# Ordering the routing of the first batches ahead of layer work where attention ends

**Trace summary.** How to read it: one execution, slowest core, us unless ns; L and a number is a source line. 1 busy time by engine, 2 the same in 40 slices (tenths; PEclk the granted TensorE clock), 3 DMA queues, 4 the chain that set the end, 5 groups by cost and what they waited for, 6 DMA issues and landing times.

```text
span 597.6 us, 16414 instructions
## 1 busy us (share of the span) xinstructions
PE 499.1 (84%) x4578; PEld 397.0 (66%) x4579; DVE 443.7 (74%) x1503; ACT 329.8 (55%) x757; POOL 395.8 (66%) x633
## 2 busy tenths in 40 slices
PE   3479999999999989878778852389889999999894
PEld 0146666666666666667656651288779989889783
DVE  5886888888888865778798889647665666666684
ACT  1246888788878965654555541356555656444200
POOL 6466666766676541367777777777777777777760
PEclk9977999999999997989988985589999999999898
DMA  7999900000000000531111115566655545545946
GB/s 206 291 312 277 277 2 1 0 0 0 0 0 2 3 1 2 158 106 61 60 56 60 55 60 174 149 171 182 171 167 139 141 131 147 147 132 143 412 167 211
DMA packets 84226, 71.34 MB, mean 119 GB/s; under 512 B 9944, under 2 KB 77752, under 8 KB 84168
## 3 DMA queue, kind: packets, MB, share of 16 engines
q1 hardware_dynamic: 66312, 48.04, 29.1%
q0 software_dynamic: 8192, 17.84, 8.1%
q10 hardware_dynamic: 9664, 4.79, 2.7%
HBM read 41.12 MB, written 32.65 MB: 123 GB/s over the span
## 4 chain that ended last, share of the span: by engine, by line
PE 42%; DVE 21%; issue 14%; SPq 8%; DVEq 5%; ACT 4%; DMA 4%; POOL 1%; ACTq 0%; POOLq 0%
PE PS L1134 8%; PE PS L1156 6%; SPq L482 5%; PE PS L1199 4%; PE PS L1211 4%; PE PS L1108 3%; DVE yidx L1974 3%; PE PS L1137 3%; PE PS L1161 2%; SPq L468 2%; DVEq L375 2%; PE PS L1185 2%; DVE YQ L1972 2%; ACT hid L865 2%; PE PS L1117 2%
## 5 line engine op out<-in xcount | busy, mean ns | idle before, releaser
L790 POOL DMA_INDIRECT ys<-YQ,yidx x128 | 123.2, 963 | 39.1 <-issue 34.2
L1553 DVE TENSOR_TENSOR L<-PS,BIAS 128x768 f32<-128x768 f32 x128 | 116.4, 950 | 31.3 <-PE PS L1137 28.7
L774 POOL DMA_INDIRECT xs<-YQ,posi x112 | 108.3, 967 | 44.4 <-issue 39.9
L838 ACT ACTIVATE PR<-L 128x768 f32<-128x768 f32 x128 | 105.4, 841 | 39.7 <-DVE L L1553 35.1
L1972 DVE SCALAR_TENSOR_TENSOR YQ<-PS,tag,YQ 128x128 f32 x192 | 67.2, 350 | 57.7 <-DVE yidx L1974 35.2
L1403 PE MATMUL PS<-BIAS,V 128*128 x384 | 76.5, 344 | 5.0 <-issue 2.9
L1403 PEld LDWEIGHTS PS<-BIAS,V 128*128 128x128 f32 x384 | 63.2, 195 | 13.4 <-issue 13.4
L1134 PE MATMUL PS<-YQ 32*128 32x256 f32 x512 | 62.5, 438 | 4.7 <-DVE L L1553 3.7
L1012 ACT ACTIVATE L<-PS 128x384 f32<-128x384 f32 x48 | 23.6, 491 | 71.9 <-PE PS L1403 67.6
L1134 PEld LDWEIGHTS PS<-YQ 32*128 32x128 f32 x512 | 30.2, 187 | 21.7 <-issue 15.5
L1211 PE MATMUL PS<-w2s,hid 128*128 128x128 f32 x256 | 34.1, 289 | 12.3 <-ACT hid L865 12.3
(11 more groups left out here) (324 smaller groups left out, 1130.8 us busy)
## 6 DMA issues: line engine op xcount, KB each, us to landing
PR<-xs SPq DMA_DIRECT2D x192, 72.0 KB
xs<-pad_row SPq DMA_DIRECT2D x1, 4608.0 KB, 24.8
xs<-pad_row SPq DMA_DIRECT2D x57, 72.0 KB, 20.4
YQ<-ys SPq DMA_DIRECT2D x8, 512.0 KB, 8.3
dist_rep<-dist_row SPq DMA_DIRECT2D x4, 768.0 KB, 7.8
X<-in_x ACTq DMA_DIRECT2D x4, 512.0 KB, 6.3
BIAS<-dist_rep SPq DMA_DIRECT2D x4, 512.0 KB, 7.2
gates<-mod_rows SPq DMA_DIRECT2D x2, 1024.0 KB, 9.5
```

Source lines behind the costliest of these rows:

```text
L774: pool.indirect_dma_start(out=xs, out_offset=bass.IndirectOffsetOnAxis(ap=posi[j][:, t * TOPK + k:t * TOPK + k + 1], axis=0), in_=ROWS[j][ ...
L790: pool.indirect_dma_start(out=ys, out_offset=bass.IndirectOffsetOnAxis(ap=yidx[:, n:n + 1], axis=0), in_=YQ[:, n * D:(n + 1) * D], in_offs ...
L838: act.activation(PR[u % 4][:, :], L[u % 2][:, :], ACT.Exp).then_inc(s["exp_done"], 1)
L1553: return dve.tensor_tensor(L[u % 2][:, :].rearrange("p (j w) -> p j w", j=2), PS[:, at:at + 2, 0:HW], BIAS[:, u, :].rearrange("p (j w) -> ...
```

**Starting point.**

| what | value |
|---|---|
| time, median | 595.48 us |
| the profiled execution | 599.7 us, span 597.6 us |
| PE busy | 499.1 us (84%) |
| DVE busy | 443.7 us (74%) |
| POOL busy | 395.8 us (66%) |
| ACT busy | 329.8 us (55%) |
| POOL scatters (L774) | 108.3 us busy in 112 records, 44.4 us idle before them |
| POOL result stores (L790) | 123.2 us busy in 128, 39.1 us idle before them |

**Task.**

```python
h = _layernorm(x) * (1 + ca) + sa
x = x + ga * attn(h)          # attention; y = y @ Wo + h; relu(rms(y) @ W1) @ W2 + y
h = _layernorm(x) * (1 + cb) + sb
scores = sigmoid(h @ gate_w.T)                   # 32 experts
_, topk_ids = top_k(scores + e_bias, 4)
topk_w = scores[topk_ids] / sum
out = sum over the 4: (silu(h @ w1) * (h @ w3) * topk_w) @ w2
x = x + gb * out
```

**Change tried.** Only the order of existing work is changed, on three engines. In the last attention batch, ScalarE applies the modulation of batch 0 before unit 6's exponentials and its tanh before unit 7's, and TensorE computes batch 0's scores before the third product group instead of after it. After attention the routing steps of batches 1, 2 and 3 stand earlier among the layer products of 2 to 5; batch 1's normalized rows are transposed in bank 0 instead of bank 4. On VectorE, batch 1 is picked and placed before the last attention rows are finished (`y_rows`) and before the first root group there, batch 2 before the second, and batch 5 before the root group of its turn.

```diff
@@ -921,6 +921,9 @@
                 context(b, 0)
                 if not first:
                     yn_T(b - 1)
+                if left == 0:
+                    act.wait_ge(s["h_kept"], NB)
+                    modulated(0, 0)
                 exp(b, 6)
                 if left >= 3:
                     make_hT(b + 3, 1 - par)
@@ -929,8 +932,7 @@
                     act.wait_ge(s["qn_done"], NB + 1 - left)
                     m_evac(2 - left, 2 - left, CTX)
                 else:
-                    act.wait_ge(s["h_kept"], NB)
-                    modulated(0, 0)
+                    scored(0, 0)
                 exp(b, 7)
                 if left in (2, 3):
                     for i in range(2):
@@ -974,26 +976,26 @@
                 for i, batch in enumerate(rows):
                     scored(*batch)
                     copies(*batch, ROW_BANKS[i])
-            scored(0, 0)
             m_evac(2, 2)
             copies(0, 0)
             context(NB - 1, 1)
             normal(1, 1, 1)
             relu(2, 2)
+            modulated(1, 1, 0)
             yn_T(NB - 1)
+            scored(1, 1)
+            m_evac(3, 3)
+            copies(1, 1)
+            relu(3, 3)
             act.activation(LM, zero[:, :].to_broadcast([P, UW]), ACT.Copy)
-            m_evac(3, 3)
-            routed(1, 1)
-            relu(3, 3)
-            copies(1, 1)
             normal(2, 2, 2)
             (p4, p5) = pairs[2]
             m_evac(*p4)
+            modulated(2, 2)
+            scored(2, 2)
             for b, n in pairs[2]:
                 y_squares(b, dust[n % 2])
-            modulated(2, 2)
             relu(*p4)
-            scored(2, 2)
             copies(2, 2)
             m_evac(*p5)
             normal(3, 3, 3)
@@ -1272,13 +1274,13 @@
                     y_out(b - 1)
                 if left >= 1:
                     pair(b + 1, 1 - par, 0)
+                if left == 0:
+                    scores(0, 0)
                 products(b, par, 2)
                 if left == 2:
                     pe.wait_ge(s["w1_scaled"], 1)
                 if left in (1, 2):
                     hidden(2 - left, 2 - left, PRE)
-                if left == 0:
-                    scores(0, 0)
 
             h_T(0, 0)
             qkv(0, 0)
@@ -1337,45 +1339,45 @@
                     hidden(*products[0])
                     m_transposes(*products[1])
                     mlp_out(*products[0])
-                if places and places[1][0] == 3:
+                if places and places[1][0] in (3, 5):
                     ranks(*places[1])
                 if products:
                     hidden(*products[1])
                     mlp_out(*products[1])
                 for i, (b, n) in enumerate(rows):
                     row_transposes(b, n, b - 1, ROW_BANKS[i])
-                if places and places[1][0] > 3:
+                if places and places[1][0] > 5:
                     ranks(*places[1])
                 for i, batch in enumerate(rows):
                     scores(*batch, ROW_BANKS[i])
             pe.wait_ge(s["l_ready"], NB * UNITS + 1)
             m_transposes(2, 2)
             products(NB - 1, 1, 3)
+            pe.wait_ge(s["yt_ready"], 2 * NB - 1)
+            ranks(0, 0)
             pe.wait_ge(s["l_ready"], NB * UNITS + 2)
             hidden(2, 2)
-            pe.wait_ge(s["yt_ready"], 2 * NB - 1)
-            ranks(0, 0)
+            row_transposes(1, 1, 0, 0)
             pe.wait_ge(s["r_th"], 1)
             pe.wait_ge(s["h2_copies"], 1)
             ctx_T(NB - 1)
             mlp_out(2, 2)
+            yn_T(NB - 1)
+            scores(1, 1)
             m_transposes(3, 3)
-            yn_T(NB - 1)
+            y_out(NB - 1)
             hidden(3, 3)
-            y_out(NB - 1)
-            row_transposes(1, 1, 1)
-            scores(1, 1)
+            ranks(1, 1)
             mlp_out(3, 3)
-            ranks(1, 1)
             (p4, p5) = pairs[2]
             m_transposes(*p4)
-            hidden(*p4)
             row_transposes(2, 2, 2)
             scores(2, 2)
+            hidden(*p4)
             m_transposes(*p5)
             mlp_out(*p4)
+            ranks(2, 2)
             hidden(*p5)
-            ranks(2, 2)
             row_transposes(3, 3, 3)
             scores(3, 3)
             mlp_out(*p5)
@@ -1906,7 +1908,7 @@
 
             def turn(products, rows, places, nxt, k):
                 for i in range(2):
-                    if places and i == 0:
+                    if places and i == 0 and places[0][0] > 2:
                         pick(*places[0])
                         place(*places[0])
                         if at_first_part(places):
@@ -1930,11 +1932,13 @@
             place(0, 0)
             normalize(NB - 1)
             mlp_out(2, 2, 0)
+            pick(1, 1)
+            place(1, 1)
             y_rows(NB - 1)
             group_stats(2, 0, TPB)
-            pick(1, 1)
-            place(1, 1)
             mlp_out(3, 3, 1)
+            pick(2, 2)
+            place(2, 2)
             group_stats(3, TPB, TPB, pairs[2])
             all_turns(dve, turn, entered=True)
```

**Estimate beforehand.** The prediction took GpSimd's single queue of 256 indirect transfers as the bound. Of at most 1.2 + 2.65 + 0.31 = 4.2 us (591.3 us), it expected about 1.6 us to be kept: 593.9 us, range 591.0 to 597.0.

**After the run.** Change in run time: +1.4%.

The changed kernel takes 604.05 us (median of 4, 602.87 to 607.18) beside 595.39 us for the kernel before: a ratio of 1.0137, 95% interval [1.0093, 1.0181]. It is slower by 8.7 us. The profiled execution is the slowest of the four: 607.18 us, with a span of 605.2 us.

A forecast was written before the change was run, and what follows sets the result against it.

The forecast's parts named there:

- GpSimd's single file of transfers sets the time: From the end of attention on, GpSimd's 256 indirect transfers, 1.26 us each, bound the kernel; starving this queue once moves the end.
- The first scatter 1.2 us earlier: At the queue's start, batch 0: VectorE waited 2.62 us for the tanh; moving it earlier brings the first scatter 1.2 us forward.
- The 2.65 us that the queue starved ahead of batch 1 should go: Ahead of batch 1's scatters: computing its positions before the last attention rows removes 2.65 us of idle time beyond the usual 0.30.
- the 4.2 us that the prediction took as the most to be won: Upper limit of the gain at GpSimd's queue: 1.2 (first scatter) + 2.65 (batch 1) + 0.31 (batch 5), giving 591.3 us.
- The cost of the reordering: In the later batches: layer products 4 and 5 behind two more batches' routing may use up batch 4's margin, reducing the 4.2 us.
- a margin of 1 us, not 4: At batch 4: positions there at about 294.85 us, the queue coming for them at 295.87, so about 1 us to spare.
- about 1.6 us: The part of the 4.2 us gain that the queue was expected to keep after the later batches' delays.
- The slower way I named: After attention: layer products slip over 3 us behind the routing, batches 4 to 7 starve the queue, about 598 us; chance 0.10.
- Batch 0's part: In the last attention batch: its tanh no longer behind the last exponentials, expected to start the first scatter 1.2 us earlier.

**Why the prediction was wrong.**

The prediction was 593.9 us (591.0 to 597.0), with a 0.10 chance of slower; measured were 604.05 us beside 595.39. The main cause of the loss is the new place of batch 2's routing. Its pick (the choice of 4 experts for each token) and place (the row numbers, for which it needs TensorE's ranks) on VectorE stand ahead of the second root group, the step that normalizes batch 3, on which batch 3's routing and, through TensorE's order, the layer product of batch 5 depend. With batch 2's part alone put back, the changed kernel took 596.37 us (ratio 1.0004 [0.9971, 1.0037]), 7.9 us less by the ratios, and that part alone in the kernel before made it 602.12 us (1.0085 [1.0054, 1.0116]), 5.1 us more. With VectorE's steps for batch 2 and the ranks alone put back, and its scores kept early, it took 597.20 us (1.0038 [1.0005, 1.0072]). Of the 7.9 us, 5.2 also went when TensorE computed batch 2's ranks one product earlier and VectorE's order stayed as changed.

- **GpSimd's single file of transfers sets the time: right for the kernel before and the changed one.** The loss shows up as starving, idle time of GpSimd's queue of scatters beyond its usual 0.30 us, ahead of batches 2 (4.20 us) and 3 (7.89 us); the transfers themselves kept their 0.96 us each, and after the scatters the stores ran on with 0.30 us between them. From the first scatter to the last store's start it took 326.9 us before and 338.0 after, 11.1 us more, for 11.7 us more starving. With batch 2's ranks one product earlier, the chain that ended last no longer ran through the stores at its end but through TensorE and VectorE, so the queue was not alone in setting the time there.
- **The first scatter 1.2 us earlier, because VectorE waited for batch 0's tanh: wrong.** In the changed kernel the tanh ended at 242.70 us and VectorE started at 245.03, 2.51 us after its last attention addition; before, the profile had named the tanh for the same 2.6 us, because it was the last event before the start. From that addition to the first scatter it took 8.04 us before and 7.93 after. That the trace now shows the scatter 2.1 us earlier is attention ending earlier in that execution (242.52 instead of 244.47 us), and this end moves from one execution to the next: with the same attention code it came at 241.68 us in the kernel before with batch 2's part alone. The trace of the kernel before held the warning: the tanh was there at 246.29 us, 0.8 us before VectorE began. Why VectorE stands for about 2.5 us here was not tested; what stands between the two instructions is the end of the branch that holds attention.
- **The 2.65 us that the queue starved ahead of batch 1 should go: half right.** 1.33 us were left in the changed kernel, and 0.06 with batch 2's part put back. But time won at batch 1 brings the queue to batch 2 sooner: with batch 2's part put back, batch 2 starved 5.45 us where it had not starved before, and the kernel was level with the one before. Seen from the first scatter, the queue was free for batch 2 by 2.5 us sooner there, and batch 2's positions came 3.9 us later. So the 4.2 us that the prediction took as the most to be won were not won even without batch 2's new place.
- **The cost of the reordering, set at 2.6 us of the 4.2 from the margin of batch 4 ("a margin of 1 us, not 4"), so that "about 1.6 us" should be left: this is the step that failed.** I held the later batches to be delayed by a little queueing, and looked at the margin of batch 4 only, the time from its positions to the queue's coming for them. Batches 2 and 3 had no more: their positions ended at 273.86 and 283.68 us in the kernel before, and the queue came for them at 275.66 and 285.76 (lines below), 1.8 and 2.1 us; batch 4's margin was 1.8 us, its positions being there at 294.07 and the queue at 295.86. Of each, 0.84 us is what lay between positions and first transfer wherever the queue waited (264.70 to 265.54 us at batch 1), which leaves 1.0, 1.2 and 1.0 us. And the sum has no term for what batch 2's pick and place hold up behind them on VectorE: 4.4 us of its own work, and the waits in it. In the changed kernel they took the 9.2 us from the end of batch 3's additions (266.35) to the root group (275.52), 4.77 us of it standing still for the tanh (1.10) and for the ranks (3.67). Placing TensorE's ranks one product earlier, which ends the second of these waits, brought 5.2 us back (ratio 1.0049 instead of 1.0137).

```profile
275.66 0.96 POOL L774 DMA_INDIRECT xs<-YQ,posi  x1 [0.31 <-issue]
...
285.76 0.95 POOL L774 DMA_INDIRECT xs<-YQ,posi  x1 [0.30 <-issue]
```

- **The slower way I named was the layer products slipping and batches 4 to 7 starving, 598 us.** The slip was right in kind (batch 5's product began at 282.01 instead of 274.17 us), wrong in place and size: batches 2 and 3 starved, and 12 us of it.
- **Batch 0's part (its scores, tanh and ranks earlier), from which I expected a gain, costs.** Alone in the kernel before it gave 598.30 us (1.0044 [1.0005, 1.0084]). Its trace, taken in the slowest of the ten executions (603.85 us), shows a way: ranks ahead of a layer product made TensorE wait 2.74 us for VectorE, and the product behind took 3.59 us at a granted clock of 0.54 instead of 1.99 us at 1.00, at the level of 1.2 GHz for most of it instead of 2.4. Which of its moves costs was not tested. The same happened to batch 5's product in the changed kernel, 3.62 us at 0.50 against 1.95 us at 1.00, after a stretch (276.30 to 282.00 us) in which TensorE was busy for 1.77 of 5.7 us. The Trainium skill, TensorE: Matmul & The Clock Gate, section "What's actually happening", states that the default state is throttled and activity releases the throttle; the traces agree in that the clock was low after these stretches of little work. The traces do not show the low clock as a cause of the loss by itself: from 240 to 300 us the granted clock was 0.97 in the kernel before, 0.86 in the changed kernel and 0.91 with batch 2's part put back, which was level with the kernel before.

Left open: with batch 2's part put back, batch 0's part should still cost its 0.4%, yet the kernel is level with before. That batch 1's earlier routing pays for it is likely from the trace (idle 0.36 us ahead of batch 1, with batch 0's part alone 6.35), but batch 1's part was not run alone, nor batch 5's. Batch 2's part cost 7.9 us on top of the rest of the change and 5.1 us alone; this difference lies within the intervals. The changed kernel has one trace, of its slowest execution (607.18 us), and in it the product ahead of batch 2's ranks took 3.37 us at a clock of 0.55, in the trace of batch 2's part alone 1.89 us; whether that is so in its other executions, and how much of the 5.2 us that the earlier ranks brought back is this clock, is not shown. And the way from the late root group to the late batch 3 is not one wait: taking `mlp_out(5)` out from behind batch 3's scores ended VectorE's idle time for it (4.37 to 0.69 us) and moved the time from 599.13 to 598.57 us only, since place(3) then stood 3.41 us for its ranks; and as the end of that kernel hangs on TensorE too, its time need not follow batch 3.

**What to carry to other kernels.**

On engines that work in program order, moving a step forward is paid for by all that now stands behind it, and the price is its waits as much as its work: before moving it, look up when its inputs are ready (here the ranks, held by a layer product on another engine) and which loop of producers its new successors feed. Work out the margin of every consumer behind a single queue, not of the latest only: here two batches with 2 us of margin lost 12 us, and time won for one consumer brings the queue sooner to the next. And a releaser that the profile names is only the last event before the start; if it came well ahead of the start (0.8 us here), something else held the engine.

**What the runs showed of the hardware.**

A wait of TensorE can cost more than its length: after 2.74 us of waiting ahead of the ranks, the eight-matmul product behind ran in 3.59 us at a granted clock of 0.54 instead of 1.99 us at 1.00. Reordering also moves such slow stretches: the kernel before had one as well, a product of 3.50 us at 0.54 some 10 us later, where this one's clock was 1.00. VectorE stood 2.5 to 2.9 us between its last instruction in the attention branch and its first behind it in all eight traces, whether the tanh that it needed ended 0.2 us (batch 0's part alone) or 1.8 us (the kernel before) after that last instruction.
